# Attention and mixture-of-experts block on one core: the order of a step's transposes on TensorE, and which of two tasks GpSimd does first

## The chip, the cores and the metric

The kernel runs on one core of one Trainium2 chip. The metric is device time in microseconds, from one launch, as the median of several runs. The kernel is one program of five engines (TensorE, VectorE, ScalarE, GpSimd and SyncE, which only starts DMAs). Each engine works through its own list of instructions in order, and engines wait for each other by semaphores.

## The reference

The input x has 32 sequences ("batches" below) of 112 rows of 512 floats.

```python
x = x + attention(layernorm(x), ctx)      # 16 heads of 32, causal, softmax over 112 keys
x = x + ffn(layernorm(x))

def attention(q, ctx):
    qp = q @ Wq.T; k, v = split(ctx @ Wkv_expand.T)
    scores = qh @ kh.T / sqrt(32), masked to the causal half
    return (softmax(scores) @ vh) @ Wout.T
def ffn(x):
    p = softmax(x @ gate_w.T)             # 8 experts, the best two of each row are used
    y = sum over the two of p_e * (silu(x @ fc1_e.T) * (x @ fc2_e.T)) @ proj_e.T
    return y + sigmoid(x @ shared_gate_w.T) * shared_ffn(x)
```

All of it is in float32. The large products are done as three products of a high and a low part each.

## The kernel before

The program has three stages: attention with the routing for the experts (phase A), the expert jobs (phase C), and the shared network (phase B). The change touches phase A alone.

**Phase A** is a software pipeline over steps. Step t = 4g + j (group g of TB = 4 batches, j = 0 to 3) works on several batches at once, each at another place of its way. Write "lag n" for the work on batch t - n. In one step TensorE does, in this order:

1. mask and scores of batch t (lines 647 and 656, banks 0 to 3 of PSUM)
2. `probsT`, lag 1: 16 transposes of the softmax's numerators, four to each of banks 7, 5, 4, 6 in this order (line 665)
3. `sumT`, lag 1: 4 transposes of `rinv_wide`, the inverse sums spread over a head's columns, into bank 5 (line 673)
4. `outT`, lag 1: values times `probsT`, 32 small products into bank 7 (line 684)
5. `normT`, lag 3: 4 transposes of `xn2`, the second layernorm, into bank 6 (line 693)
6. `proj`, lag 2: the output projection, 12 products into bank 4 (line 567, names `wout`)
7. `router`, lag 3: the gate's logits into bank 4 (line 716), and for j = 2 the small `rank` products
8. `next_front`: `q` (24 products, bank 5) and `k` (6 products, bank 7) of a pair of batches ahead of t, then `xT`, 4 transposes of `xn1` (the first layernorm of the batch four ahead, line 580) into bank 6
9. `value` of the next step's batch (bank 4), with which the next step begins.

A bank is written only when its reader is done with what stood in it. `take` makes TensorE wait for the bank's `emptied` semaphore, whose count comes from the table `TURNS`: the users of each bank in the order of a step. The readers are these. ScalarE empties `probsT` with four copies (line 901), `sumT` (`rinvT`, line 890), `q` and `k` (line 862) and `value` (line 895). VectorE empties `outT` (`attnT`, line 1287), `normT` (`xn2T`, line 1274), `proj` (`x`, line 1296), `router`, and `xT` (`xT_lo`, line 1225, after ScalarE has made `xT_hi`, line 856).

ScalarE in a step: `value`, the four copies of `probsT`, 16 exponentials (line 912) with `rinvT` in their middle, `aT_hi`, then `q`, `k`, `xT_hi`.

VectorE in a step: `rinv` (reciprocal of the sums, line 1254), `xT_lo`, the maxima of the scores (line 1262), statistics for `xn1` (line 1200), `xn2T`, `xn1` (line 1213), `attnT`, `x` (the row sum x1), logits, statistics for `xn2`, parts of the routing, `aT_lo`.

GpSimd in a step: waits for `rinv` and makes `rinv_wide` (line 1097), then waits for VectorE's statistics of x1 and makes `xn2` (`inverse_root`, lines 1051 and 1053, then line 1105), then splits half of the context, does `inverse_root` for `xn1`, and starts the indirect stores of the routing lists (line 1071).

The first groups (g = 0 to 3) and the last are written out; groups 4 to 6 run in a loop. The two groups after the last batch (g >= NG = 8) drain the pipeline; in them `proj` already stands ahead of `normT`. In the first steps most parts have no batch: `there(g, j, lag)` says whether a part is done. `xT` is done in steps 0 to 27, `q` and `k` in steps 0 to 29, `normT` in steps 3 to 34.

Of the kernel before, what the change touches and what calls it, by code (L numbers as in the profile page):

```python
# [15 lines left out]
P = 128  # L16
SEQ = 112
# [34 lines left out]
for _j in range(TB):  # L52
    TURNS += [((_j, "value", 0), 0, 4)]
    TURNS += [((_j, "probsT", k), 1, (7, 5, 4, 6)[k]) for k in range(4)]
    TURNS += [((_j, "sumT", 0), 1, 5), ((_j, "outT", 0), 1, 7),
              ((_j, "normT", 0), 3, 6), ((_j, "proj", 0), 2, 4), ((_j, "router", 0), 3, 6)]
    if _j == 2:
        TURNS += [((_j, "rank", 0), 2 * TB, 4)]
    TURNS += [((_j, "q", 0), -2, 5), ((_j, "k", 0), -2, 7), ((_j, "xT", 0), -TB, 6)]


class Turns:
# [30 lines left out]
def build_program(nc, x, ctxT, wq, wkv, wout, gates, w_experts, w_shared, out):  # L93
# [17 lines left out]
    with ctx:  # L111
# [449 lines left out]
        def _(pe):  # L561
# [50 lines left out]

            def next_front(g, j):
                at, to = half_of(j)
                if there(g, j, -2):
                    if j == 0 and is_first(g):
                        for i in (2, 3):
                            wait_emptied(pe, 0, -1, "x0", i)
                    elif j % 2 == 0:
                        wait_emptied(pe, g, j - 1, "xT")  # L620
                    queries(take(g, j, "q"), HALVES[j % 2], at, to)
                    pe.wait_ge(S["ctx_split"], halves_split(g, j))
                    keys(take(g, j, "k"), HALVES[j % 2], at, to)
                if there(g, j, -TB):
                    pe.wait_ge(S["xn1_ready"], g * TB + j + TB + 1)
                    rows_across(take(g, j, "xT"), j)

            def step(g, j):
                t = g * TB + j
# [29 lines left out]
                if there(g, j, 1):  # L659

                    pe.wait_ge(S["exp_done"], 2 * t)
                    for i in range(4):
                        b = take(g, j, "probsT", i)
                        for r in range(4):
                            mm = pe.transpose(psum[0:SEQ, b, r * SEQ:(r + 1) * SEQ],  # L665
                                              probs[:, (j + 1) % 2, 4 * r + i, :], ident[0:SEQ, 0:SEQ])
                        mm.then_inc(filled[b], 1)
                if there(g, j, 1):

                    pe.wait_ge(S["rinv_spread"], t)  # L670
                    b = take(g, j, "sumT")
                    for m in range(KC):
                        mm = pe.transpose(psum[:, b, m * SEQ:(m + 1) * SEQ], rinv_wide[:, 4 * m:4 * m + 4, :].rearrange("s h d -> s (h d)"),  # L673
                                          ident[0:SEQ, 0:SEQ])
                    mm.then_inc(filled[b], 1)
                if there(g, j, 1):

                    wait_emptied(pe, g, j - 1, "value")
                    b = take(g, j, "outT")
                    for m in range(KC):  # L680
                        wait_emptied(pe, g, j, "probsT", m)
                        for r in range(4):
                            h = 4 * m + r
                            mm = pe.matmul(psum[r * HD:(r + 1) * HD, b, m * SEQ:(m + 1) * SEQ], v_sb[:, (j + 1) % 2, h * HD:(h + 1) * HD],  # L684
                                           probsT[:, h, :], start=True, stop=True)
                    mm.then_inc(filled[b], 1)
                def normT():
                    if there(g, j, 3):

                        pe.wait_ge(S["xn2_ready"], t - 2)  # L690
                        b = take(g, j, "normT")
                        for k in range(KC):
                            mm = pe.transpose(psum[:, b, k * SEQ:(k + 1) * SEQ], xn2[:, (j + 1) % 2, k * P:(k + 1) * P], ident[0:SEQ, 0:SEQ])  # L693
                        mm.then_inc(filled[b], 1)

                def proj():
                    if there(g, j, 2):

# [5 lines left out]
                                               for k in range(KC)]).then_inc(filled[b], 1)  # L704


                for part in ((proj, normT) if isinstance(g, int) and g >= NG else (normT, proj)):
                    part()
                if there(g, j, 3):

                    if is_first(g):
# [135 lines left out]
        def _(act):  # L847
# [32 lines left out]
            def body(g):  # L880
                if is_first(g):
                    first_front()
                for j in range(TB):
                    t = g * TB + j
                    def rinv_to_rows():
                        b = turns.bank("sumT")
                        if there(g, j, 2):
                            wait_emptied(act, g, j - 1, "outT")
                        wait_filled(act, g, j, "sumT")
                        act.activation(rinvT[:, :], bank(b, P, GT), ACT.Copy).then_inc(emptied[b], 1)  # L890

                    if there(g, j, 0):
                        b = turns.bank("value")
                        wait_filled(act, g, j, "value")
                        act.activation(v_sb[:, j % 2, :], bank(b, SEQ), ACT.Copy).then_inc(emptied[b], 1)
                    if there(g, j, 1):

                        for i in range(4):
                            b = turns.bank("probsT", i)
                            wait_filled(act, g, j, "probsT", i)  # L900
                            act.activation(probsT[:, 4 * i:4 * i + 4, :].rearrange("s h q -> s (h q)"), bank(b, SEQ, GT), ACT.Copy).then_inc(emptied[b], 1)

                        if not there(g, j, 0):
                            rinv_to_rows()
                    if there(g, j, 0):

                        at_least(act, S["rinv_made"], t - 1)
                        for i in range(2):
                            act.wait_ge(S["max_made"], 2 * t + i + 1)
                            for r in HALVES[i]:  # L910
                                for m in range(KC):
                                    done = act.activation(probs[:, j % 2, 4 * r + m, :], psum[0:SEQ, r, m * SEQ:(m + 1) * SEQ], ACT.Exp,  # L912
                                                          bias=minus_max[:, r, m:m + 1], scale=SCALE,
                                                          accum_out=rsum[:, j % 2, 4 * m + r:4 * m + r + 1])
                            done.then_inc(S["exp_done"], 1)
                            if i == 0 and there(g, j, 1):
                                rinv_to_rows()
                    if there(g, j, 1):

                        if there(g, j, 3):  # L920
                            wait_filled(act, g, j - 1, "proj")
                        wait_emptied(act, g, j, "outT")
                        act.activation(aT_hi[:, (j + 1) % 2, :, :].rearrange("p k s -> p (k s)"), attnT[:, :], ACT.Copy).then_inc(S["attnT_hi_made"], 1)
                    if j == TB - 1 and there(g, 0, 4):
                        act.wait_ge(S["router_z"], 2 * g)
                        act.activation(rt["e"][:, :, :], rt["z"][:, :, :], ACT.Exp).then_inc(S["router_exp"], 1)
                        act.activation(rt1["ge"][:, :], rt1["g"][:, :], ACT.Exp, scale=-1.0).then_inc(S["router_exp"], 1)
                    if there(g, j, -2):
                        evacuate(g, j, "q", 0, qT, HALVES[j % 2], *half_of(j))
                        evacuate(g, j, "k", 0, kT, HALVES[j % 2], *half_of(j))  # L930
                    if there(g, j, -TB):
                        x_hi(g, j, "xT", 0, turns.bank("xT"))

            groups(act, body, 1)
            act.wait_ge(S["exp_done"], 2 * NB)
# [87 lines left out]
        def _(pool):  # L1023
# [65 lines left out]
            def body(g):  # L1089
                for j in range(TB):  # L1090
                    t = g * TB + j
                    if there(g, j, 1):
                        if there(g, j, 2):
                            wait_filled(pool, g, j - 1, "sumT")
                        pool.wait_ge(S["rinv_made"], t)
                        settled(pool)
                        pool.tensor_copy(rinv_wide[:, :, :], rinv[:, :].unsqueeze(2).to_broadcast([SEQ, HEADS, HD])).then_inc(S["rinv_spread"], 1)
                    if there(g, j, 3):
                        inverse_root(mv2, rs2, (j + 1) % 2, "stats2", "rstd2_made", t - 2)
                        if there(g, j, 5):  # L1100
# [3 lines left out]
                        settled(pool)  # L1104
                        pool.tensor_scalar(xn2[:, (j + 1) % 2, :], x1[:, (j + 1) % 2, :], mv2[:, (j + 1) % 2, 0:1], rs2[:, (j + 1) % 2, 1:2],
                                           ALU.subtract, ALU.mult).then_inc(S["xn2_ready"], 1)
                    if j == 0 and before(g, NG):
                        split_context(2 * g + 2, g, 1)
                    if j == 2 and before(g, NG - 1):
# [491 lines left out]
```

## Time and profile before

| | |
|---|---|
| median of 3 runs | 1655.21 us (1654.87 to 1656.95) |
| profiled execution, its own time | 1659.46 us |
| its span, first to last instruction | 1657.7 us |
| TensorE busy | 1558.9 us, 94% of the span |
| VectorE busy | 860.6 us, 52% |
| ScalarE busy | 613.0 us, 37% |
| GpSimd busy | 552.2 us, 33% |
| mean granted TensorE clock | 0.975 |

Phase A takes the first 490 us or so. The profile is one execution; it gives the start and duration of each instruction, and at an idle time the instruction that ended it. Times in it count from the first instruction.

### The profile page before, as it was taken

What the parts mean: (1) busy time and instruction counts of PE and PEld (TensorE: products, weight loads), DVE (VectorE), ACT (ScalarE), POOL (GpSimd) and SP (SyncE); (2) the same over time, 40 slices, a digit from 0 to 9 for tenths busy, and PEclk for the clock granted to TensorE, in tenths of its full rate; (3) what the DMA queues carried; (4) which work ended last, traced back from release to release, by engine and by line L of the source; (5) the groups of instructions that cost most, each with busy time, mean ns of one, the idle gap of its engine ahead of it and who ended that gap; (6) DMA issues with size and microseconds to landing.
All of it is one profiled execution on the core that took longest, in us unless ns stands there. A gap on an engine that the chain in (4) does not pass through costs nothing.

```text
span 1657.7 us, 32046 instructions
## 1 busy us (share of the span) xinstructions
PE 1558.9 (94%) x11388; PEld 1328.0 (80%) x11388; DVE 860.6 (52%) x1661; ACT 613.0 (37%) x1946; POOL 552.2 (33%) x507
## 2 busy tenths in 40 slices
PE   4999999999833999999999999999999999999998
PEld 4788878888723999999999997888888888888886
DVE  4567667776554666666666664532323223333322
ACT  3778767777702333333333333321111111111111
POOL 4233445554454655556555531101010100000010
PEclk9999999999966999999999999999999999999999
DMA  5233434443324666666666655321120303030110
GB/s 168 76 92 91 91 85 91 89 87 70 85 45 144 235 243 237 238 237 237 245 242 237 237 189 204 128 88 40 47 77 4 109 18 102 25 102 25 51 52 26
DMA packets 82465, 202.71 MB, mean 122 GB/s; under 512 B 37424, under 2 KB 38448, under 8 KB 77648
## 3 DMA queue, kind: packets, MB, share of 16 engines
q1 hardware_dynamic: 70208, 168.44, 31.6%
q0 software_dynamic: 12176, 33.20, 6.2%
q8 instruction: 50, 0.82, 0.2%
q14 instruction: 31, 0.25, 0.1%
HBM read 153.64 MB, written 47.97 MB: 122 GB/s over the span
## 4 chain that ended last, share of the span: by engine, by line
PE 86%; issue 5%; DVE 3%; POOL 3%; DMA 2%; ACT 1%; another core or an unknown queue 0%; DVEq 0%; SPq 0%; POOLq 0%; ACTq 0%
PE psum L567 53%; PE psum L833 13%; PE psum L783 8%; PE psum L665 3%; PE psum L656 2%; PE psum L684 2%; PE psum L756 1%; POOL lists_dram L1071 1%; PE psum L693 1%; PE psum L673 1%; PE psum L716 1%; PE psum L580 1%; DVE wj_lo L1468 1%; DMA wj_raw<-in_w_experts 1%; PE psum L647 1%
## 5 line engine op out<-in xcount | busy, mean ns | idle before, releaser
L1179 POOL DMA_INDIRECT routed<-expert_out_dram,slot_b x56 | 55.3, 987 | 575.5 <-DVE slot_b L1530 383.4
L567 PE MATMUL psum<-nT_hi,ws_hi 128*128 128x512 f32 x616 | 243.2, 395 | 3.6 <-DVE nT_lo L1478 3.6
L567 PE MATMUL psum<-nT_hi,ws_lo 128*128 128x512 f32 x616 | 244.8, 397 | 0.0
L567 PE MATMUL psum<-nT_lo,ws_hi 128*128 128x512 f32 x616 | 244.2, 396 | 0.0
L1517 DVE TENSOR_TENSOR h_s<-psum,silu_s 128x512 f32<-128x512 f32 x77 | 53.3, 692 | 363.9 <-PE psum L567 359.7
L567 PE MATMUL psum<-gT_hi,wj_hi 128*128 128x256 f32 (+1 forms) x840 | 233.1, 278 | 1.2 <-DVE gT_lo L1449 1.2
L567 PE MATMUL psum<-gT_hi,wj_lo 128*128 128x256 f32 (+1 forms) x840 | 232.8, 277 | 0.0
L567 PE MATMUL psum<-gT_lo,wj_hi 128*128 128x256 f32 (+1 forms) x840 | 232.8, 277 | 0.0
L1141 POOL TENSOR_SCALAR wj_hi<-wj_raw 128x2816 fp32r<-128x2816 f32 x68 | 136.7, 2028 | 147.5 <-PE psum L783 102.2
L912 ACT ACTIVATE probs<-psum,minus_max 112x112 f32<-112x112 f32 x512 | 176.3, 432 | 3.1 <-DVE minus_max L1264 3.1
L1468 DVE TENSOR_TENSOR wj_lo<-wj_raw,wj_hi 128x2816 fp32r<-128x2816 f32 x70 | 170.3, 2435 | 7.6 <-POOL wj_hi L1141 4.5
L567 PEld LDWEIGHTS psum<-gT_hi,wj_hi 128*128 128x128 f32 (+1 forms) x840 | 150.9, 180 | 6.7 <-issue 1.8
L567 PEld LDWEIGHTS psum<-gT_lo,wj_hi 128*128 128x128 f32 (+1 forms) x840 | 151.0, 180 | 2.7
L1011 ACT ACTIVATE silu_s<-psum 128x512 f32<-128x512 f32 x77 | 46.0, 598 | 285.3 <-PE psum L567 285.3
L1152 POOL DMA_INDIRECT xg<-normed_dram,job_ids x70 | 130.8, 1868 | 60.5 <-DMA job_ids<-lists_dram 43.1
L567 PEld LDWEIGHTS psum<-gT_hi,wj_lo 128*128 128x128 f32 (+1 forms) x840 | 150.8, 180 | 0.0
L912 ACT ACTIVATION_READ_ACCUMULATOR probs<-psum,minus_max 112x1 f32 x512 | 146.3, 286 | 0.0
L567 PEld LDWEIGHTS psum<-nT_hi,ws_hi 128*128 128x128 f32 x616 | 116.2, 189 | 31.9 <-issue 4.0
L567 PEld LDWEIGHTS psum<-nT_lo,ws_hi 128*128 128x128 f32 x616 | 116.0, 188 | 28.2
L567 PEld LDWEIGHTS psum<-nT_hi,ws_lo 128*128 128x128 f32 x616 | 116.0, 188 | 27.4
L1014 ACT ACTIVATE hs_hi<-h_s 128x512 fp32r<-128x512 f32 x77 | 48.7, 632 | 234.4 <-DVE h_s L1517 234.4
L833 PE MATMUL psum<-ws_lo,hs_hi 128*128 128x512 f32 x308 | 121.4, 394 | 0.0
(193 smaller groups left out, 3300.7 us busy)
## 6 DMA issues: line engine op xcount, KB each, us to landing
wj_raw<-in_w_experts SPq DMA_DIRECT2D x35, 2176.0 KB, 8.7
expert_out_dram<-y_c SPq DMA_DIRECT2D x35, 512.0 KB, 2.7
wj_raw<-in_w_shared SPq DMA_DIRECT2D x11, 768.0 KB, 4.4
x_in<-in_x SPq DMA_DIRECT2D x32, 224.0 KB, 4.0
x_res<-in_x SPq DMA_DIRECT2D x32, 224.0 KB, 3.1
x_dram<-x SPq DMA_DIRECT2D x32, 224.0 KB
normed_dram<-xn SPq DMA_DIRECT2D x32, 224.0 KB, 3.1
normedT_dram<-xn2T SPq DMA_DIRECT2D x32, 224.0 KB, 3.8
```

The costliest lines, as they stand in the source:

```text
L567: mm = pe.matmul(out_ap, u, v, start=(n == 0), stop=(n == last))
L665: mm = pe.transpose(psum[0:SEQ, b, r * SEQ:(r + 1) * SEQ], probs[:, (j + 1) % 2, 4 * r + i, :], ident[0:SEQ, 0:SEQ])
L783: mm = pe.matmul(bank(j), u, v, start=(i == 0 and q == 0), stop=(i == 2 and q == 2))
L833: mm = pe.matmul(bank(j), u, v, start=(i == 0 and q == 0), stop=(i == SC - 1 and q == 2))
L912: done = act.activation(probs[:, j % 2, 4 * r + m, :], psum[0:SEQ, r, m * SEQ:(m + 1) * SEQ], ACT.Exp, bias=minus_max[:, r, m:m + 1], scal ...
L1011: act.activation(silu_s[:, :], bank(b), ACT.Silu).then_inc(emptied_b[b], 1)
L1014: act.activation(hs_hi[:, i % 2, :], h_s[:, :], ACT.Copy).then_inc(S["hs_hi_made"], 1)
L1141: pool.tensor_scalar(wj_hi[p][:, part], wj_raws[p][:, part], 1.0, 0.0, ALU.mult, ALU.add).then_inc(S["wc_hi_made"], 1)
L1152: pool.indirect_dma_start(out=xg[p][:, j, :], out_offset=None, in_=normed_dram, in_offset=bass.IndirectOffsetOnAxis(ap=job_ids[p][:, j:j + ...
L1179: pool.indirect_dma_start(out=routed[:, b % 2, c, :], out_offset=None, in_=expert_out_dram, in_offset=bass.IndirectOffsetOnAxis(ap=slot_b[ ...
L1468: dve.tensor_tensor(wj_lo[p][:, cols], wj_raws[p][:, cols], wj_hi[p][:, cols].bitcast(F32), ALU.subtract).then_inc(S["wc_split"], 1)
L1517: dve.tensor_tensor(h_s[:, :], bank(b), silu_s[:, :], ALU.mult).then_inc(emptied_b[b], 1)
```

## The change

- TensorE: `normT` moves from behind `outT` to the place between `sumT` and `outT`, in all groups but the draining ones, where it stays behind `proj`.
- TensorE: `xT` moves from behind `k` to the place ahead of `q`, behind the router. So `q` and `k` come last.
- ScalarE: `xT_hi` moves ahead of the copies of `q` and `k`.
- PSUM: `xT` moves from bank 6 to bank 7 and `k` from bank 7 to bank 6; the table `TURNS` has `xT` ahead of `q` and `k`.
- GpSimd: the making of `xn2` (with its two small instructions and its waits) comes ahead of `rinv_wide`, in all groups.

No instruction is added or taken away.

```diff
-    TURNS += [((_j, "q", 0), -2, 5), ((_j, "k", 0), -2, 7), ((_j, "xT", 0), -TB, 6)]
+    TURNS += [((_j, "xT", 0), -TB, 7), ((_j, "q", 0), -2, 5), ((_j, "k", 0), -2, 6)]
...
             def next_front(g, j):
                 at, to = half_of(j)
+                if there(g, j, -TB):
+                    pe.wait_ge(S["xn1_ready"], g * TB + j + TB + 1)
+                    rows_across(take(g, j, "xT"), j)
                 if there(g, j, -2):
...
                     keys(take(g, j, "k"), HALVES[j % 2], at, to)
-                if there(g, j, -TB):
-                    pe.wait_ge(S["xn1_ready"], g * TB + j + TB + 1)
-                    rows_across(take(g, j, "xT"), j)
...
                     mm.then_inc(filled[b], 1)                      # sumT
+                if not (isinstance(g, int) and g >= NG):
+                    normT()
                 if there(g, j, 1):                                 # outT
                     wait_emptied(pe, g, j - 1, "value")
...
-                for part in ((proj, normT) if isinstance(g, int) and g >= NG else (normT, proj)):
-                    part()
+                proj()
+                if isinstance(g, int) and g >= NG:
+                    normT()
...
# ScalarE
+                    if there(g, j, -TB):
+                        x_hi(g, j, "xT", 0, turns.bank("xT"))
                     if there(g, j, -2):
                         evacuate(g, j, "q", 0, qT, HALVES[j % 2], *half_of(j))
                         evacuate(g, j, "k", 0, kT, HALVES[j % 2], *half_of(j))
-                    if there(g, j, -TB):
-                        x_hi(g, j, "xT", 0, turns.bank("xT"))
...
# GpSimd
-                    if there(g, j, 1):
-                        if there(g, j, 2):
-                            wait_filled(pool, g, j - 1, "sumT")
-                        pool.wait_ge(S["rinv_made"], t)
-                        settled(pool)
-                        pool.tensor_copy(rinv_wide[:, :, :], ...).then_inc(S["rinv_spread"], 1)
                     if there(g, j, 3):
                         inverse_root(mv2, rs2, (j + 1) % 2, "stats2", "rstd2_made", t - 2)
...
                         pool.tensor_scalar(xn2[:, (j + 1) % 2, :], x1[:, (j + 1) % 2, :], ...).then_inc(S["xn2_ready"], 1)
+                    if there(g, j, 1):
+                        if there(g, j, 2):
+                            wait_filled(pool, g, j - 1, "sumT")
+                        pool.wait_ge(S["rinv_made"], t)
+                        settled(pool)
+                        pool.tensor_copy(rinv_wide[:, :, :], ...).then_inc(S["rinv_spread"], 1)
```

## Rows read from the trace of the kernel before

**Rows 1.** Busy time by stretch: us, busy time and instructions of each engine, granted TensorE clock, DMA

```profile
31.00:57.00 26.00, 19.34 (x238) 16.41 (x236) 12.84 (x23) 19.11 (x80) 3.75 (x8) 0.80 0.40 131
57.00:107.00 50.00, 49.96 (x630) 42.76 (x615) 31.60 (x62) 40.10 (x167) 15.44 (x25) 1.00 0.28 81
449.00:489.00 40.00, 18.31 (x121) 14.59 (x121) 18.83 (x78) 3.80 (x11) 21.35 (x25) 0.70 0.33 70
```

**Rows 2.** Waits from 57 to 449 us, longest of TensorE's: total us, times, longest

```profile
PE psum L693 <- POOL xn L1105: 2.1, 3, 1.2
```

**Rows 3.** Timeline of step 20, from 296.07: start, us, engine, line, operation

```profile
296.07 0.40 PE L647 MATMUL psum<-mask_r,ident_r 32*32 32x448 bf16 x16
...
297.38 1.75 PE L665 MATMUL psum<-ident,probs 112*112 112x112 f32 x16
299.05 0.60 PE L673 MATMUL psum<-ident,rinv_wide 112*128 112x112 f32 x4
299.58 0.97 PE L684 MATMUL psum<-probsT,v_sb 112*32 112x112 f32 x32
300.48 0.60 PE L693 MATMUL psum<-ident,xn 112*128 112x112 f32 x4
300.86 0.46 PE L567 MATMUL psum<-wout_hi,aT_hi 128*112 128x512 f32 x1
...
304.41 0.35 PE L567 MATMUL psum<-xT_hi,wq_hi 128*128 128x224 f32 x1
...
307.84 0.55 PE L580 MATMUL psum<-ident,xn 112*128 112x112 f32 x4
...
309.01 0.40 PE L647 MATMUL psum<-mask_r,ident_r 32*32 32x448 bf16 x16
```

**Rows 4.** Timeline of the same step: ScalarE's third and fourth copy of probsT, VectorE's attnT

```profile
298.88 0.98 ACT L901 ACTIVATE probsT<-psum 112x448 f32<-112x448 f32 x2
...
303.01 0.63 DVE L1287 TENSOR_TENSOR attnT<-psum,rinvT 128x448 f32<-128x448 f32 x1 [0.26 <-ACT rinvT L890]
```

**Rows 5.** Timeline of step 2, which has no normT and no router: outT, proj, q

```profile
60.39 0.97 PE L684 MATMUL psum<-probsT,v_sb 112*32 112x112 f32 x32
61.29 0.48 PE L567 MATMUL psum<-wout_hi,aT_hi 128*112 128x512 f32 x1
...
64.15 0.27 PE L567 MATMUL psum<-xT_hi,wq_hi 128*128 128x224 f32 x1
```

**Rows 6.** Timeline of step 22, from 322.28: VectorE's xT_lo, GpSimd's xn2, TensorE's normT

```profile
323.73 0.56 DVE L1225 TENSOR_TENSOR xT_lo<-psum,xT_hi 128x448 fp32r<-128x448 f32 x1
...
325.83 2.08 POOL L1105 TENSOR_SCALAR xn<-x,mv,rs 112x512 f32<-112x512 f32 x1 [0.31 <-POOL rs L1053]
...
327.97 0.60 PE L693 MATMUL psum<-ident,xn 112*128 112x112 f32 x4 [1.20 <-POOL xn L1105]
```

**Rows 7.** Timeline of TensorE in steps 0 and 1, from 30.91

```profile
32.23 0.37 PE L567 MATMUL psum<-xT_hi,wq_hi 128*128 128x224 f32 x1
...
40.08 1.01 PE L580 MATMUL psum<-ident,xn 112*128 112x112 f32 x4 [4.24 <-DVE xn L1213]
...
42.29 0.59 PE L647 MATMUL psum<-mask_r,ident_r 32*32 32x448 bf16 x16
...
44.60 2.07 PE L665 MATMUL psum<-ident,probs 112*112 112x112 f32 x16
...
50.56 0.37 PE L567 MATMUL psum<-xT_hi,wq_hi 128*128 128x224 f32 x1 [2.41 <-ACT rinvT L890]
...
56.81 0.40 PE L647 MATMUL psum<-mask_r,ident_r 32*32 32x448 bf16 x16
```

**Rows 8.** Timeline of the first draining step, and TensorE's last normT

```profile
449.56 0.18 DVE L1203 BATCH_NORM_AGGREGATE mv<-stat 112x2 f32<-112x6 f32 x1
...
452.02 0.61 POOL L1097 COPY rinv_wide<-rinv 112x512 f32<-112x512 f32 x1 [7.65 <-DVE rinv L1254]
...
452.69 0.60 PE L673 MATMUL psum<-ident,rinv_wide 112*128 112x112 f32 x4 [2.06 <-POOL rinv_wide L1097]
...
452.71 0.19 POOL L1051 TENSOR_SCALAR rs<-mv 112x1 f32<-112x1 f32 x1
...
453.86 2.08 POOL L1105 TENSOR_SCALAR xn<-x,mv,rs 112x512 f32<-112x512 f32 x1 [0.31 <-POOL rs L1053]
...
475.75 1.01 PE L693 MATMUL psum<-ident,xn 112*128 112x112 f32 x4 [4.71 <-POOL xn L1105]
```

More of the change, by code:

```diff
@@ L667, in step, with normT @@
                         mm.then_inc(filled[b], 1)
+                def normT():
+                    if there(g, j, 3):
+                        pe.wait_ge(S["xn2_ready"], t - 2)
+                        b = take(g, j, "normT")
+                        for k in range(KC):
+                            mm = pe.transpose(psum[:, b, k * SEQ:(k + 1) * SEQ], xn2[:, (j + 1) % 2, k * P:(k + 1) * P], ident[0:SEQ, 0:SEQ])
+                        mm.then_inc(filled[b], 1)
                 if there(g, j, 1):
@@ L686, in step @@
                     mm.then_inc(filled[b], 1)
[L687 to L694, printed above, removed]
                 def proj():
@@ L1091, in body @@
                     t = g * TB + j
-                    if there(g, j, 1):
-                        if there(g, j, 2):
-                            wait_filled(pool, g, j - 1, "sumT")
-                        pool.wait_ge(S["rinv_made"], t)
-                        settled(pool)
-                        pool.tensor_copy(rinv_wide[:, :, :], rinv[:, :].unsqueeze(2).to_broadcast([SEQ, HEADS, HD])).then_inc(S["rinv_spread"], 1)
                     if there(g, j, 3):
@@ L1106, in body @@
                                            ALU.subtract, ALU.mult).then_inc(S["xn2_ready"], 1)
+                    if there(g, j, 1):
[3 more added lines that the diff above has]
+                        settled(pool)
+                        pool.tensor_copy(rinv_wide[:, :, :], rinv[:, :].unsqueeze(2).to_broadcast([SEQ, HEADS, HD])).then_inc(S["rinv_spread"], 1)
                     if j == 0 and before(g, NG):
```

## The prediction

> **What bounds the kernel now.** I began with the busy time by stretch, because a share over the whole span says little of one stage. The reader is to see in it that TensorE is the bound of attention's steady part: from 57 to 107 us it is busy for 49.96 of 50.00 us at a granted clock of 1.00, which is the 2.4 GHz level, while VectorE, ScalarE and GpSimd have room [rows 1]. Two stretches are different: the start (31 to 57 us, clock 0.80) and the drain behind the last batch (449 to 489 us, TensorE busy 18.31 of 40 us) [rows 1]. Next the waits: from 57 to 449 us TensorE waits for GpSimd's second norm for 2.1 us in all, three times [rows 2]. That is the most that an earlier `xn2` could give back there. Then the timeline of one steady step, number 20: it lasts 309.01 - 296.07 = 12.94 us, and TensorE goes from part to part without a stop [rows 3]. So each wait that the change puts into such a step is paid in full, once per step, and only a wait that it takes away is a gain.
>
> **Places in a step.** I count from the step's first mask product. `sumT` starts at 2.98, `outT` at 3.51, `normT` at 4.41, `proj` at 4.79, `q` at 8.34 and `xT` at 11.77 [rows 3].
>
> **Part 1, `normT` ahead of `outT`.** The work is the same. What changes is when bank 6 is asked for. `normT` writes bank 6, and the user of bank 6 ahead of it in the step is the fourth part of `probsT`, which ScalarE copies out last. The fourth copy ends at 298.88 + 0.98 = 299.86, so at 3.79 [rows 4]. In the old order `normT` comes at 4.41, and `outT`, which needs the fourth copy only for its last quarter, hides the copy. In the new order TensorE would want bank 6 at about 3.51, where `outT` starts now. It has to wait until 3.79, plus a reaction that I take from step 22, where `xn2` ends at 327.91 and `normT` starts at 327.97: 0.06 us [rows 6]. So `normT` starts at 3.85. Behind the waiting instruction on TensorE stands everything: `outT`, `proj`, `router`, `xT`, `q`, `k` and the next scores, for which VectorE and then ScalarE wait. ScalarE can't come earlier, as its four copies follow TensorE's transposes.
>
> From 3.85, `normT` needs the time from its own start to the start of what follows. With `outT` following it I take `sumT`'s, 299.58 - 299.05 = 0.53 [rows 3], because `sumT` is the same four transposes with `outT` behind them; in its old place `normT` took only 0.38 [rows 3]. Then `outT` to `proj` takes 61.29 - 60.39 = 0.90, from the step that has no `normT` between [rows 5]. `proj` starts at 3.85 + 0.53 + 0.90 = 5.28 in place of 4.79: 0.49 us a step. In the written-out steps `outT` starts at 60.39 - 56.81 = 3.58 [rows 5, 7], 0.07 later than in the loop, while the copy's end is set by the earlier transposes; I take 0.43 there. The bound below is the wait and nothing else, with both moved transposes at their old prices: 3.85 less the 3.51 (3.58) at which TensorE is there, so 0.34 and 0.27. Above I allow 0.60, should the copy end 0.1 later. I take the middle value, since it is made from the rows of the same pairs of neighbours.
>
> How often: `normT` is moved in steps 3 to 31. Steps 21, 22, 30 and 31 are not regular, so 25 count in full, 10 in the loop and 15 written out: 10 x 0.49 + 15 x 0.43 = 11.4 us. In step 22 the old wait of 1.20 us for `xn2` goes [rows 6], but there VectorE ends `xT_lo` only at 324.29, 2.01 into the step, and in the new plan the first part of `probsT` shares bank 7 with `xT`, so it can't start at its 1.31 [rows 3, 6]; I put that step at nothing. Steps 21 and 30 also lose part of their old 2.1 us of waits [rows 2]; I count 0.3 for the two together. The steady part costs 11.7 us.
>
> **Part 2, `xT` ahead of `q`, and the banks.** Four transposes cost about 0.32 to 0.38 wherever they stand. In a regular step `xT` would start near 8.34, and it needs bank 7 empty from `outT`: VectorE's `attnT` ends at 303.64, which is 7.57 [rows 3, 4]. So nothing waits, and I cost it at zero in steps 3 to 27 (bounds -0.05 and +0.05 a step, 1.3 us). If the cover goes, each step pays what `attnT` ends behind 8.34. ScalarE gets `xT` sooner and `q` and `k` no later than it can use them.
>
> The start is another matter. In step 0 TensorE does `q` and `k` from 32.23 and then idles for 4.24 us until `xn1` is ready, at 40.08 [rows 7]. The new order puts `xT`, which waits for that `xn1`, ahead of `q` and `k`, so the cover is gone: TensorE idles from 32.23 to 40.08, and then still has `q` and `k`. By step 20 `q` and `k` take 307.84 - 304.41 = 3.43 and `xT` with `value` 309.01 - 307.84 = 1.17 [rows 3]. On top comes the low clock after an idle time. After the 4.24 us of idle the same transposes took 1.01 us against 0.55 [rows 3, 7], the 1.2 GHz level; from 40.08 to the `probsT` of the next step took 4.52 us against 1.17 + 1.31 = 2.48, and `probsT` itself 2.07 against 1.75 [rows 3, 7], so 2.4 us were lost in all. I take the same 2.4 for the longer idle. Step 1 then begins at 40.08 + 3.43 + 1.17 + 2.4 = 47.1 in place of 42.29: 4.8 us later. In step 1 `q` waited for ScalarE's `rinvT` until 50.56 and the rest took 6.25 us against 4.60 at the high clock, 1.65 lost [rows 3, 7]. Now the others have had time to catch up, and `xT` waits for `attnT`, at 7.63; the step lasts 7.63 + 4.60 + 1.65 = 13.9 us in place of 14.52: 0.6 back. In step 2, which has neither `normT` nor router, `proj` ends at 64.15 - 56.81 = 7.34 and `xT` waits for `attnT` until 7.6: 0.3 [rows 5, 7]. The start costs 4.8 - 0.6 + 0.3 = 4.5 us. Bounds: 2.5 (low clock no matter, 2 us less) and 6.5.
>
> **Part 3, GpSimd.** In steady steps the statistics for `xn2` come ahead of `rinv`, so `xn2` first delays nothing by much and makes it early; GpSimd has room [rows 1]. The gain is the 2.1 us already counted. In the first draining step it turns round. The statistics end at 449.74; GpSimd waited then for `rinv` and ended `rinv_wide` at 452.63, and TensorE's `sumT` was waiting for it [rows 8]. The block of `xn2` takes 455.94 - 452.71 = 3.23 [rows 8]. Now it runs first, from 449.8 to 453.05, then `rinv_wide` to 453.75: 1.1 us later. With it go `outT`, `proj`, the statistics and the later norms. The last `normT`, which waits 4.71 us for GpSimd [rows 8], waits for a norm whose statistics come out of this chain, not for GpSimd's order. Step 31 also passes on some 0.4 us. The drain costs 1.5 us; bounds 0.5 and 2.5. Phase C is only shifted.
>
> **Sum.** 11.7 + 4.5 + 1.5 = 17.7 us. On the profiled execution: 1659.46 + 17.7 = 1677.2. The median of the runs is 4.25 below the profiled time, so 1655.21 + 17.7 = 1672.9, some 1.1% slower. A change within 0.2% (3.3 us) is what a measurement of this kernel can't tell from none.
>
> **Rivals.**
> - *The bank wait is hidden.* If ScalarE ended the fourth copy by 3.45, before TensorE asks for bank 6, only start and drain would cost: 1655.2 + 6.0 - 2.1 = 1659.1. Against it: the copy's end at 3.79 hangs on TensorE's own transposes. Chance 0.08. With the start hidden too, it would be no change, 1655 or so: 0.04.
> - *Faster.* The earlier `xn2` takes all waits for it away, the 2.1 us and the 4.71 of the last `normT` [rows 2, 8], and neither bank nor start costs: 1655.2 - 6.8 = 1648.4. It decides only if the last norm's statistics were ready long before GpSimd took them up. The long idle times of GpSimd speak against that. Chance 0.05.
> - *The clock falls in every step.* The change puts 24 transposes in a row, with a short stop in it. If TensorE then dropped to the lower level, the 3.8 us of `outT` and `proj` would lose some 1.6 us as after the idle of step 1, in 27 steps: 43 us more, 1716. Against it: 20 transposes already stand in a row (from 297.38 to 299.58) at a granted clock of 1.00 [rows 1, 3]. Chance 0.03. The Trainium skill, page "TensorE: Matmul & The Clock Gate", Part 4, says that transposes don't count as busy time for TensorE's clock as other products do; by that rule this rival would gain, but the trace does not bear it out.
> - *The start costs much more or less*, inside the forecast's range.
>
> **How the numbers follow.** The forecast has 0.80. With the lower bounds the sum is 10 x 0.34 + 15 x 0.27 + 0.3 - 1.3 + 2.5 + 0.5 = 9.5, and with the upper ones 25 x 0.60 + 0.3 + 1.3 + 6.5 + 2.5 = 25.6. That gives 1664.7 to 1680.8 for the forecast; as the bounds hardly fall together, this range holds about 0.8 with little beyond it. Reaching down to the hidden bank wait would add little for 5 us; I set 1663 to 1681. Chances: faster 0.05; same 0.05; slower the rest, 0.90.
>
> **What would show it.** `normT` of a steady step starts 3.85 after the mask, with an idle time of about 0.3 us released by ScalarE's `probsT`; `proj` starts near 5.28; the step lasts 13.4 us. In step 0 `xT` still starts near 40.1 after nearly 8 us of idle, and step 1 near 47. In the first draining step `xn2` ends ahead of `rinv_wide`. The prediction is wrong if ScalarE's copies end earlier against TensorE, if steps last 12.94 us, or if the first `xn1` comes sooner.

## The result and the profile after

The changed kernel takes 1677.02 us (median of 4 runs, 1675.51 to 1678.79); in the same session the kernel before took 1655.6 us (1654.87 to 1656.95). The ratio is 1.0129, 95% interval 1.0111 to 1.0146: 1.3% slower, 21.4 us. The forecast was 1672.9, with a range of 1663 to 1681. One of the twelve runs of e8 below took 3138.15 us, for which the record shows no reason; it is left out of that ratio.

The profiled execution after took 1675.51 us, its span is 1673.6 us; against the profiled execution before that is 15.9 us more. Most of what lacks to 21.4 is a single event in the trace of before: in its step 14 TensorE stood still for 2.42 us inside `outT` ("issue"), the clock fell behind it, and the step lasted 17.98 us; in the experiments e3 and e4 below, whose steady steps are as long as before, it lasts 13.78 and 13.80. So 4.2 us of the profile before belong to no part of the program. The view is TensorE's timeline in step 14 before:

```profile
219.38 0.60 PE L684 MATMUL psum<-probsT,v_sb 112*32 112x112 f32 x8 [2.42 <-issue]
```

These eight products are the last quarter of `outT`, and the copy that they need had ended at 214.55 + 1.84 = 216.39.

| stretch (from the profiles) | before | after | difference |
|---|---|---|---|
| first mask of step 0 | 30.91 | 30.38 | -0.5 |
| steps 0, 1, 2 | 11.38, 14.52, 11.84 | 15.93, 13.90, 12.33 | +4.4 |
| steps 3 to 30 | 370.6 (366.4 without the event) | 377.3 | +6.7 (+10.9) |
| step 31 to the experts' first transposes | 77.8 | 83.3 | +5.5 |
| phases C and B | 1140.7 | 1140.5 | -0.2 |

**A steady step.** The view is the timeline of step 20 after, which starts at 303.85; [rows 3] and [rows 4] show it before.

```profile
303.85 0.40 PE L647 MATMUL psum<-mask_r,ident_r 32*32 32x448 bf16 x16
...
305.16 1.75 PE L665 MATMUL psum<-ident,probs 112*112 112x112 f32 x16
...
305.80 1.84 ACT L904 ACTIVATE probsT<-psum 112x448 f32<-112x448 f32 x4 [1.25 <-PE psum L665]
...
306.83 0.60 PE L682 MATMUL psum<-ident,rinv_wide 112*128 112x112 f32 x4
...
307.69 0.60 PE L674 MATMUL psum<-ident,xn 112*128 112x112 f32 x4 [0.26 <-ACT probsT L904]
...
308.23 0.97 PE L695 MATMUL psum<-probsT,v_sb 112*32 112x112 f32 x32
...
309.13 0.48 PE L567 MATMUL psum<-wout_hi,aT_hi 128*112 128x512 f32 x1
...
317.26 0.40 PE L647 MATMUL psum<-mask_r,ident_r 32*32 32x448 bf16 x16
```

The reader is to see that ScalarE's four copies end at 305.80 + 1.84 = 307.64, which is 3.79, as before, and that `normT` starts at 3.84, held by them. `outT` follows at 4.38, `proj` at 5.28, and the step lasts 13.41 in place of 12.95. The waits of TensorE from 57 to 449.8 us say how regular that is (total us, times, longest):

```profile
PE psum L674 <- ACT probsT L904: 7.8, 28, 0.3
PE psum L726 <- DVE x L1299: 0.8, 3, 0.3
```

There are 28 waits of 0.28 us. The waits for `xn2` of [rows 2] are gone.

**The start.** TensorE's timeline from 30 us; [rows 7] shows it before.

```profile
39.53 1.01 PE L580 MATMUL psum<-ident,xn 112*128 112x112 f32 x4 [7.77 <-DVE xn L1216]
40.22 0.54 PE L567 MATMUL psum<-xT_hi,wq_hi 128*128 128x224 f32 x1
...
43.97 0.38 PE L567 MATMUL psum<-xT_hi,wq_lo 128*128 128x224 f32 x1
...
46.31 0.40 PE L647 MATMUL psum<-mask_r,ident_r 32*32 32x448 bf16 x16
...
54.03 0.64 PE L580 MATMUL psum<-ident,xn 112*128 112x112 f32 x4 [3.16 <-DVE attnT L1290]
...
60.21 0.40 PE L647 MATMUL psum<-mask_r,ident_r 32*32 32x448 bf16 x16
```

TensorE idles for 7.77 us in one piece, and `q` then runs at the lower level until 43.97. What was the cover of `xn1` before is now work behind it.

**The drain.** First the busy time by stretch (us, busy time and instructions of each engine, granted clock, DMA), then the timeline from step 31 on; [rows 8] shows the drain before.

```profile
446.00:450.00 4.00, 3.44 (x36) 2.51 (x35) 2.40 (x7) 2.91 (x17) 0.00 (x0) 1.00 0.28 68
450.00:454.00 4.00, 4.00 (x61) 3.65 (x46) 2.90 (x8) 1.49 (x3) 3.60 (x4) 0.57 0.51 165
467.50:471.90 4.40, 4.40 (x17) 3.22 (x14) 0.00 (x0) 0.00 (x0) 2.60 (x3) 0.62 0.02 0
```

```profile
450.16 1.71 PE L656 MATMUL psum<-kT,qT 32*112 32x112 f32 x32
...
451.80 2.68 PE L665 MATMUL psum<-ident,probs 112*112 112x112 f32 x16
...
461.43 0.18 DVE L1206 BATCH_NORM_AGGREGATE mv<-stat 112x2 f32<-112x6 f32 x1
...
462.93 2.52 POOL L1102 TENSOR_SCALAR xn<-x,mv,rs 112x512 f32<-112x512 f32 x1 [0.31 <-PE psum L665]
...
465.40 0.60 POOL L1109 COPY rinv_wide<-rinv 112x512 f32<-112x512 f32 x1
...
466.06 0.60 PE L682 MATMUL psum<-ident,rinv_wide 112*128 112x112 f32 x4 [3.35 <-POOL rinv_wide L1109]
...
467.50 0.77 PE L567 MATMUL psum<-wout_hi,aT_hi 128*112 128x512 f32 x1
...
491.14 1.01 PE L674 MATMUL psum<-ident,xn 112*128 112x112 f32 x4 [4.71 <-POOL xn L1102]
```

Three things are to be seen. GpSimd does `xn2` first and `rinv_wide` ends at 466.00, so `sumT` waits for 3.35 us and not for 2.06. The `proj` behind it runs mostly at the lower level (granted clock 0.62 from 467.50 to 471.90) and takes 4.39 us to `normT` (before 2.85). And already in step 31 the scores take 1.71 us and `probsT` 2.68 (in other steps 1.05 and 1.75): the granted clock is 0.57 while TensorE is busy for 4.00 of 4.00 us.

### The profile page after: what moved, and what is told of

Read it like the earlier page. It is cut to its first block, busy times and chain, and to the rows that moved or that the text cites. A ratio compares the mean times of both kernels' runs of the same rounds, so it can differ in the third digit from the quotient of the medians.

```text
span 1673.6 us, 32019 instructions
## 1 busy us (share of the span) xinstructions
PE 1564.9 (94%) x11388; PEld 1329.6 (79%) x11388; DVE 858.3 (51%) x1661; ACT 615.3 (37%) x1946; POOL 554.8 (33%) x507
## 4 chain that ended last, share of the span: by engine, by line
PE 63%; issue 2%; DVE 2%; DMA 1%; ACT 0%; POOL 0%; DVEq 0%; SPq 0%; ACTq 0%; POOLq 0%
PE psum L567 41%; PE psum L836 13%; PE psum L786 8%; PE psum L759 1%; DVE wj_lo L1471 1%; DMA wj_raw<-in_w_experts 1%; DVE h_c L1461 1%; ACT hc_hi L963 0%; DVE hc_lo L1466 0%; DVE gT_lo L1452 0%; DMA xg<-normed_dram,job_ids 0%; POOL wj_hi L1144 0%; DVE nT_lo L1481 0%; DVE base L1547 0%; DVE ws_lo L1476 0%
```

## The experiments

Each was timed against the kernel before on the same chip: e1 to e4 together (before 1653.22 us, 13 runs), e5 to e8 (1655.59, 23 runs) and e9 to e11 (1658.51, 17 runs). So ratios are compared, and not times across these groups; the interval of a ratio stands behind it.

**One part of the change alone.** e1 is the kernel before with `normT` moved:

```diff
+                if not (isinstance(g, int) and g >= NG):
+                    normT()
                 if there(g, j, 1):                                 # outT
```

> The kernel before with normT ahead of outT and nothing else. Theory (the wait for bank 6): normT starts at 3.85 and proj at 5.28 in the loop's steps, each step 0.47 us longer, 11 to 12 us in all, start and drain as before: about 1667. Rival (GpSimd's order makes the steady loss, rinv_wide comes too late for sumT): no change here, 1655.6. In the few steps where xn2 is ready only after 3.85 (3.9 to 5.6 in the old GpSimd order) TensorE should wait for xn2 instead.

Measured: 1672.16 us, ratio 1.0116 (1.0100 to 1.0131), more than expected. TensorE's waits from 57 to 440 us:

```profile
PE psum L674 <- ACT probsT L904: 5.7, 19, 0.6
PE psum L674 <- POOL xn L1108: 3.8, 8, 0.7
```

Most of the regular steps of the loop last 13.45 to 13.54 us (after 13.41). What is more is a second wait: `normT` asks for `xn2` some 0.5 us sooner, and in GpSimd's old order it isn't always there (`normT` at 4.25 in step 29, 4.42 in step 30, 5.18 in step 31). So this part alone makes most of the loss. The three parts alone (e1, e2 and e3) add up to some 29 us, more than the 21.4 of the change: the waits of e1 for `xn2` stand in the traces only beside GpSimd's old order.

e2 is the kernel before with GpSimd's new order alone:

```diff
+                    if there(g, j, 3):     # xn2
...
                     if there(g, j, 1):     # rinv_wide
...
-                    if there(g, j, 3):     # xn2
```

> The kernel before with xn2 ahead of rinv_wide on GpSimd and nothing else. Theory: steady steps as before (12.95), waits for xn2 gone (up to 2 us back), the drain 3 to 5 us longer, since sumT waits for rinv_wide and the idle time of over 3 us is followed by the low clock: about 1658. Rival (the drain's loss comes from TensorE's new order): no change, 1654 to 1655.6.

Measured: 1657.37 us, ratio 1.0029 (1.0018 to 1.0039). That is some 2 us more than expected. The waits for `xn2` are gone, and the drain takes more than that. Its timeline, GpSimd and TensorE:

```profile
443.67 2.52 POOL L1099 TENSOR_SCALAR xn<-x,mv,rs 112x512 f32<-112x512 f32 x1 [0.31 <-POOL rs L1053]
...
446.14 0.61 POOL L1106 COPY rinv_wide<-rinv 112x512 f32<-112x512 f32 x1
...
446.80 1.01 PE L673 MATMUL psum<-ident,rinv_wide 112*128 112x112 f32 x4 [4.08 <-POOL rinv_wide L1106]
...
447.74 1.72 PE L684 MATMUL psum<-probsT,v_sb 112*32 112x112 f32 x32
```

`sumT` waits for 4.08 us and then it, `outT` (1.72 for 0.97) and `proj` run at the lower clock. In step 31 `sumT` waits as well, until 4.27. The first `rank` of the drain starts 44.64 behind step 31's mask, 4.7 later than before (39.91).

e3 is the kernel before with `xT` ahead of `q` on TensorE and ScalarE, as in the change's diff, and its banks:

```diff
-    TURNS += [((_j, "q", 0), -2, 5), ((_j, "k", 0), -2, 7), ((_j, "xT", 0), -TB, 6)]
+    TURNS += [((_j, "xT", 0), -TB, 7), ((_j, "q", 0), -2, 5), ((_j, "k", 0), -2, 6)]
```

> The kernel before with xT ahead of q and k, xT_hi ahead of their copies and the banks of xT and k exchanged, nothing else. Theory: step 0 lasts 15.9 in place of 11.4, step 1 0.6 less, step 2 0.5 more, steady steps unchanged: 4.4 us more, about 1660. Rival (the exchange of banks costs in each step): over 1664.

Measured: 1658.89 us, ratio 1.0031 (1.0019 to 1.0043). Steps 0 to 2 last 16.31, 13.91 and 12.32; the steady steps are 12.91 (before 12.95) and 12.98 (13.01). So the time is as expected; the order costs at the start and gives 0.03 us a step. In this profile the drain too is 1.9 us longer than before, since its `proj` ran at the lower clock behind an idle time of 2.05 us, of which more below.

**The disputed wait.** e4 is the changed kernel with the bank of `normT` emptied first:

```diff
-    TURNS += [((_j, "probsT", k), 1, (7, 5, 4, 6)[k]) for k in range(4)]
+    TURNS += [((_j, "probsT", k), 1, (6, 5, 4, 7)[k]) for k in range(4)]
```

> The changed kernel with the banks of the first and the fourth part of probsT exchanged, so that normT's bank 6 is the one that ScalarE empties first (at 2.5) and outT's bank 7 the one emptied last (3.79). Theory: normT starts at 3.51 with no wait, outT at 4.04, proj at 4.94 in place of 5.28; 0.34 us a step back, 8.5 us in all: about 1668.5. Rival (the loss is the price of the transposes' new neighbours, not the bank): no change, 1677.

Measured: 1661.35 us, ratio 1.0049 (1.0035 to 1.0063), against the change's 1.0129. Its step 20:

```profile
296.94 0.40 PE L647 MATMUL psum<-mask_r,ident_r 32*32 32x448 bf16 x16
...
298.89 1.84 ACT L904 ACTIVATE probsT<-psum 112x448 f32<-112x448 f32 x4 [1.25 <-PE psum L665]
...
299.92 0.60 PE L682 MATMUL psum<-ident,rinv_wide 112*128 112x112 f32 x4
...
300.36 0.55 PE L674 MATMUL psum<-ident,xn 112*128 112x112 f32 x4
...
300.84 0.97 PE L695 MATMUL psum<-probsT,v_sb 112*32 112x112 f32 x32
...
301.74 0.48 PE L567 MATMUL psum<-wout_hi,aT_hi 128*112 128x512 f32 x1
```

With `normT` in its new place and its bank free, it starts at 3.42, `outT` at 3.90, `proj` at 4.80, and the step lasts 12.93 us: the whole 0.48 us is the bank, none of it the order. This is the experiment that settles the steady part. It gives back some 13 us in place of the 8.5 expected, as the expectation counted the wait alone. In the drain the exchange has a price: the first part of `probsT`, now in bank 6, waits 0.42 us there for VectorE's logits. (The router writes bank 6 and not 4, as its entry in `TURNS`, `((_j, "router", 0), 3, 6)`, shows.)

**Start and drain undone.** e5 is the changed kernel with step 0 in its old order:

```diff
+                late = is_first(g) and j == 0
-                if there(g, j, -TB):
+                if there(g, j, -TB) and not late:
...
+                if late:                   # behind k
+                    pe.wait_ge(S["xn1_ready"], g * TB + j + TB + 1)
+                    rows_across(take(g, j, "xT"), j)
```

> The changed kernel with step 0 alone in the old order (q, k, then xT, on TensorE and on ScalarE). Theory: the start's loss is the idle time ahead of xT with q and k no longer under it; step 0 lasts 11.4 again and the kernel is 4 to 5 us faster than the changed one, some 16 to 17 us slower than before. Rival (the lost time at the start is made up later by other waits): no difference from the changed kernel, +21.

Measured: 1675.0 us, ratio 1.0120 (1.0105 to 1.0135). In the trace step 3 starts at 69.47 in place of 72.54, so 3.1 us came back there; steps 0 and 1 last 11.38 and 15.08. This is less than the 4 to 5 us expected, because step 1 became 1.2 us longer than in the changed kernel (13.90). In the time it isn't clear: the loss of 19.4 us is not the 16 to 17 expected, the intervals overlap, and phases C and B were 2.5 us longer in this profile (1143.0).

e6 is the changed kernel with `rinv_wide` first again in the draining groups (g >= NG):

```diff
+                    old = isinstance(g, int) and g >= NG
+                    if old and there(g, j, 1):
+                        ...                # rinv_wide
                     if there(g, j, 3):     # xn2
...
-                    if there(g, j, 1):
+                    if not old and there(g, j, 1):
```

> The changed kernel with rinv_wide ahead of xn2 on GpSimd in the draining steps alone. Theory: sumT of the first draining step starts 3.8 us behind its probsT in place of 5.1, and with the shorter idle time less of proj runs at the low clock: 1.3 to 3 us back, some 18.5 to 20 us slower than before. Rival (the drain's loss has nothing to do with GpSimd's order): +21.

Measured: 1673.56 us, ratio 1.0114 (1.0100 to 1.0129). `sumT` stands 3.58 behind `probsT` (5.10 after), the `proj` behind it is at the full clock again, and `rank` starts at 41.50 in place of 44.72: 3.2 us back in the trace, a little more than the 1.3 to 3 expected. The low clock in step 31 is still there (`probsT` 2.65 us).

e7 is e4 with the old order in step 0, and from step 31 on GpSimd's and `normT`'s old order.

> The changed kernel with all three losses taken out: the banks of probsT exchanged, step 0 in the old order, and from step 31 on the old orders on GpSimd and for normT. Theory: steady steps of 12.93, start and drain as before, no waits for xn2: 1 to 3 us faster than the kernel before, 0.998 to 0.9995. Rival (another loss is left): over 2 us slower than before.

Measured: 1657.19 us, ratio 1.0013 (1.0003 to 1.0022). The expected gain of 1 to 3 us did not come, and the rival's loss of over 2 us is at the upper side of the interval. The start was not wholly undone: steps 1 and 2 last 15.23 and 12.34 us (before 14.52 and 11.84). And in this profile the drain's `proj` ran at the lower clock behind an idle time of 2.04 us, which it did not in the kernel before; that makes 1.5 us. The steady part, 363.6 us for steps 3 to 30, is as long as in e2 (363.9), which has the old order on TensorE. So the new order brings no gain there that counts.

e8 is the kernel before with GpSimd's new order in steps 3 to 30 alone.

> The kernel before with xn2 ahead of rinv_wide on GpSimd in steps 3 to 30 alone. Theory: GpSimd's order gives in the steady part (waits for xn2, 1 to 2 us) and takes in the drain; without the drain's part it is 1 to 2 us faster than before. Rival (the steady part is not changed by it): the same as before, within 0.5 us.

Measured: 1656.72 us, ratio 1.0003 (0.9993 to 1.0013). The gain of 1 to 2 us that was expected isn't seen; the interval reaches from 1.2 us faster to 2.2 slower. This profile had the same event in step 14 as before (17.72 us). e2 has the same order on TensorE and in its profile step 14 lasts 13.80, so the order alone does not bring the event on.

**The same wait in the kernel before.** If a bank's place in the order of the copies costs that much, the kernel before may pay for one too. `sumT` starts at 2.98 [rows 3], and its bank 5 is emptied by the second copy. The timeline of ScalarE in the kernel before, from 298.5 to 298.6, shows the first two copies as one row:

```profile
298.01 0.98 ACT L901 ACTIVATE probsT<-psum 112x448 f32<-112x448 f32 x2 [1.24 <-PE psum L665]
```

They end at 298.99, which is 2.92, and `sumT` follows 0.06 us later, the reaction seen in step 22 [rows 6]. So there is a wait of the same kind, too short to stand in the list of waits. e9 is the kernel before with bank 5 first:

```diff
-    TURNS += [((_j, "probsT", k), 1, (7, 5, 4, 6)[k]) for k in range(4)]
+    TURNS += [((_j, "probsT", k), 1, (5, 7, 6, 4)[k]) for k in range(4)]
```

> The kernel before with one change: the four probsT tiles lie in the banks 5, 7, 6, 4 instead of 7, 6, 5, 4, so that the bank that sumT takes (5) is emptied by the first copy (2.50 us behind the step's first mask) and not by the third. Theory (TensorE waits at every step for the copies of probsT out of the banks that it needs next): sumT starts at 2.90 instead of 2.98 to 3.07, what follows it comes up to 0.2 us sooner, the step lasts 12.8 to 12.9 us instead of 12.95 to 13.01, and the kernel is 3 to 6 us faster than before (a ratio of .996 to .998). Rival (the waits only move on to outT): no change within 0.2%.

(The order before was 7, 5, 4, 6 and bank 5 the second to be emptied, and not as the expectation has it.) Measured: 1650.3 us (6 runs, 1647.75 to 1652.27), ratio 0.9958 (0.9943 to 0.9973). Its step 20:

```profile
289.12 0.40 PE L647 MATMUL psum<-mask_r,ident_r 32*32 32x448 bf16 x16
...
292.01 0.55 PE L673 MATMUL psum<-ident,rinv_wide 112*128 112x112 f32 x4
...
292.49 0.97 PE L684 MATMUL psum<-probsT,v_sb 112*32 112x112 f32 x32
...
293.40 0.60 PE L693 MATMUL psum<-ident,xn 112*128 112x112 f32 x4
...
293.77 0.46 PE L567 MATMUL psum<-wout_hi,aT_hi 128*112 128x512 f32 x1
```

`sumT` starts at 2.89 and `outT` 0.48 behind it, not 0.53, and every regular step lasts 12.83 us (before 12.95 in the loop and 13.01 outside it). In the profiles some 4 us against the kernel before come from these steps, and 2.9 us from the steps 21, 22, 29 and 30, which in the kernel before are lengthened by waits for `xn2` and its copy `xn2T` and other delays that did not occur here. Of the 2.9 us, 2.2 are not shown to come from the banks: e3, with the old banks, lacks them too (22: 13.54, 29: 12.65, 30: 10.57). This version beats both kernels; its slowest run (1652.27) is below the fastest of the kernel before in the same group (1652.71).

e10 is e7 with the banks in the order in which TensorE asks for them, (5, 6, 7, 4).

> The changed kernel with its start, its draining steps and the last place of normT as before (as in the kernel with all parts mended), and probsT in the banks 5, 6, 7, 4, in the order in which sumT, normT, outT and proj take them. Theory (the wait for a bank is the steady loss, and an order that fits leaves no wait): sumT at 2.90, normT at 3.28, outT at 3.67, proj at 4.57, a step of 12.7 us, 4 to 6 us less than the mended kernel with banks 6, 5, 4, 7, and 2 to 5 us less than the kernel before. Rival (something else paces the steps: the products of normT, the copy of pT): the same time as the mended kernel, 0.1% over before.

Measured: 1650.93 us, ratio 0.9967 (0.9955 to 0.9980). Its step 20:

```profile
289.69 0.40 PE L651 MATMUL psum<-mask_r,ident_r 32*32 32x448 bf16 x16
...
291.64 1.85 ACT L911 ACTIVATE probsT<-psum 112x448 f32<-112x448 f32 x4 [1.24 <-PE psum L669]
...
292.59 0.55 PE L686 MATMUL psum<-ident,rinv_wide 112*128 112x112 f32 x4
...
292.97 0.55 PE L678 MATMUL psum<-ident,xn 112*128 112x112 f32 x4
...
293.45 0.97 PE L700 MATMUL psum<-probsT,v_sb 112*32 112x112 f32 x32
```

`sumT` starts at 2.90 and `normT` at 3.28, as expected, but `outT` at 3.76 and not 3.67. It starts before the last copy ends (3.80), so it does not wait for that one. What the expectation had too low is the time from four transposes to `outT`: 0.48 us here, as from `normT` in e4 and from `sumT` in e9, against 0.38 from `sumT` to `normT`. The old order pays 0.48 once and 0.37 once as well (e9: 292.01 to 292.49 and 293.40 to 293.77), so the order makes no difference. The step is 12.79 to 12.83 us, as in e9, and not 12.7. So the new order on TensorE gains nothing over the old one with banks that fit.

e11 is the changed kernel with `normT` behind `outT` in the steps 28 to 31 alone.

```diff
+                last = isinstance(g, int) and NB - 4 <= t < NB
-                if not (isinstance(g, int) and g >= NG):
+                if not (isinstance(g, int) and g >= NG) and not last:
                     normT()
...
+                if last:
+                    normT()
                 proj()
```

> The changed kernel with normT in its old place, behind outT, in the steps 28 to 31 alone. Theory (the bank waits of the last steps bring on the low clock at the start of step 31): step 31 starts at the full clock, its scores take 1.05 us as in other steps and not 1.71, pT 1.75 and not 2.68, and the kernel is 2.5 to 3 us faster than the changed one, a ratio of about 1.011. Rival (the low clock there comes from the start of the attention's later part or from the run's history): the clock falls there all the same, and only the 4 x 0.45 = 1.8 us of bank waits come back.

Measured: 1674.35 us, ratio 1.0099 (1.0082 to 1.0115). Its step 31:

```profile
449.44 1.05 PE L656 MATMUL psum<-kT,qT 32*112 32x112 f32 x32
450.43 1.75 PE L665 MATMUL psum<-ident,probs 112*112 112x112 f32 x16
453.36 0.61 PE L682 MATMUL psum<-ident,rinv_wide 112*128 112x112 f32 x4 [1.18 <-POOL rinv_wide L1112]
```

The clock stays up, and the loss by the ratio is some 5 us smaller than the changed kernel's, though the intervals overlap; in the profiles 3.4 us came back from step 28 on. That agrees with the theory, but it does not settle it: e1 had the waits of the last steps too, longer ones, and its step 31 ran at the full clock.

## Why the prediction was right, and where it was not

- **What bounds the steady part**: right. A wait of 0.26 us put into TensorE's list was paid in every step.
- **`normT` waits for the fourth copy**: right in place and size. Start forecast 3.85, measured 3.84; `proj` 5.28 and 5.28; the step 13.4 and 13.41 (13.48 to 13.50 outside the loop). The steady part was put at 11.7 us and measured as 10.9. The difference is step 22, put at nothing: it lasts 14.05 us in place of 14.88, since the wait for `xn2` went and `probsT` did not wait for bank 7. The prediction had taken `xT_lo` at its old place, to 2.01; with `xT` ahead of `q` it ends at 0.64. The three waits of [rows 2] stand in steps 22, 30 and 31 (1.20, 0.32 and 0.64 us), not in step 21 as the prediction had it, which changes its sum by little.
- **The lower bound of that wait** (0.34 and 0.27 us, "the wait and nothing else") was no true one. It took TensorE to be ready at 3.51, where `outT` stood. e4 shows that with a free bank `normT` starts at 3.42, and that all of the 0.48 us hangs on the bank. The middle value was right for another reason than the one given for it: it held 0.43 of wait and 0.05 of `normT` itself (0.53 to `outT` behind a stop, 0.48 without).
- **`xT` ahead of `q` in steady steps**: put at zero, measured in e3 as a gain of 0.03 us a step.
- **The start**: forecast 4.8 - 0.6 + 0.3 = 4.5; measured 4.55 - 0.62 + 0.49 = 4.4. The longer idle had been given the 2.4 us of low clock of the shorter one; from `xT` to the next step it cost 46.31 - 39.53 - 4.60 = 2.2.
- **The drain**: this is the step that failed. It was put at 1.5 us with an upper bound of 2.5, and measured as 5.5. Its GpSimd term (1.1 us) was of about the right size: the time from `probsT` to the end of `rinv_wide` grew by 1.3, as `xn2` itself took 2.52 us and not 2.08. What was left out is the lower clock. TensorE's longer idle is followed by it in `proj`, 1.5 us; the start had been costed with this very effect, the drain not. Step 31, put at 0.4, passes on 1.5: the first draining `probsT` starts 11.14 behind step 31's mask and not 9.65. This goes with the low clock in step 31, since in e2 and e11, where `sumT` of that step is as late (4.27 and 4.25) but the clock stays up, it starts at 9.65 as before. What `normT`'s new place adds to it no run separates; in e1, at the full clock but with `normT` held until 5.18, it starts at 10.23. Of the last 1.2 us, 0.4 lie in the third draining step, where `normT` took 0.95 us in place of 0.55, and 0.7 behind the first `rank` product; what makes these 0.7 stays open. e2 shows that GpSimd's order alone costs 4.7 us in the drain, and e6 that undoing it in the draining groups gives 3.2 back.
- **The sum**: 17.7 forecast. The profiles give 15.9, and 20.1 without the 4.2 us of the event in step 14: 4.0 more in the drain, 0.8 less in the steady part, 0.1 less at the start, and 0.7 less in the first and last rows of the table, which no part of the change explains. The medians give 21.4.
- **The rivals.** Hidden bank wait: out, 28 waits of 0.28 us. Faster by the early `xn2`: the waits of [rows 2] did go, but by e8 that is worth 1.2 us at most, and e3 and e9, which keep GpSimd's old order, have no wait in step 22 either (13.54 and 13.47), so its 1.20 us belonged to that execution; the last `normT` waits 4.71 us for GpSimd as before, as was argued. Clock falling in every step: out. 24 transposes stand in a row from 305.16 to 308.23 with a stop of 0.26 us in them, and the granted clock is 1.00 all through the steps 20 to 22 (the view by stretch):

```profile
303.85:344.10 40.25, 39.37 (x486) 33.51 (x486) 28.91 (x74) 30.26 (x125) 22.37 (x32) 1.00 0.40 77
```

  The Trainium skill, page "TensorE: Matmul & The Clock Gate", Part 4, says that transposes don't count as busy time for that clock. The trace shows no fall with 24 of them in a row of 3.07 us; what a longer row would do no run here shows.

The time lies inside the range, although the range was worked out with a drain bound that was 3 us too low; the other terms had left room. That part of the hit is luck.

## What to carry to other kernels

Before moving a part within a full engine's list, look up which PSUM bank it will ask for and how late in its neighbour's sequence of copies that bank is emptied. The order of banks is free to choose, and matching it to the order in which they are asked for was worth 0.4% in e9, while none of the moves of work tried here made the kernel faster. A loss found in a changed kernel is also worth looking for in the one before. And where an idle time on TensorE grows, price the lower clock behind it everywhere, not just where it was first seen.

## What the runs showed of the hardware

- The granted clock fell to 0.57 with TensorE busy for 4.00 of 4.00 us, at the start of step 31 (in the changed kernel, e5 and e6). The 4 us ahead of it had TensorE busy for 3.44 us, exactly as much as in the kernel before and in e11, where it did not fall. The same two stretches in the kernel before:

```profile
435.42:439.42 4.00, 3.44 (x36) 2.51 (x34) 2.50 (x7) 3.00 (x18) 0.19 (x1) 1.00 0.41 65
439.42:443.42 4.00, 3.99 (x93) 3.40 (x80) 3.27 (x9) 2.75 (x8) 2.49 (x4) 1.00 0.67 166
```

  e11 points to the stops of the steps before, e1, which has longer ones and kept 1.00, against them; the cause stays open.
- An idle of about 2 us ahead of the drain's `sumT` was followed by the lower clock in e3, e7 and e8 (2.03 to 2.05 us) and not in the kernel before, e6, e9 and e10 (2.06, 1.84, 2.04 and 2.09). It costs 1.5 to 1.6 us. Where the idle was 2.60 us (e1) or more (the changed kernel 3.35, e5 3.38, e4 3.54, e11 4.06, e2 4.08) it followed each time, and cost 1.5 to 2.8 us. What decides near 2 us these runs don't show.
- TensorE can stand still for 2.42 us in a sequence of products that waits for nothing that the profile shows (step 14, "issue"), and some 2 us of low clock follow. It was seen in two of the thirteen profiles (before and e8); its cause is open. So two profiles' spans are only comparable after such an event has been looked for.
